# Rounding the attention values on VectorE into a small 16-bit buffer, where GpSimd rounded them in place

## The chip, the cores and the metric

The kernel runs on one core of a Trainium2 chip. The metric is the device time of one execution in microseconds (us). The engines of the core work at the same time, each through its own list of instructions, and wait for one another by semaphores: TensorE (PE) multiplies and transposes, VectorE (DVE), ScalarE (ACT) and GpSimd (POOL) do elementwise work, and SyncE (SP) starts the transfers.

## The reference

The whole program is one layer in three parts: cross attention of 256 latents to 4,096 context tokens (16 heads of 32), a self attention, and a feed-forward part. The change lies in the cross attention, whose queries, keys and values are quantized to 8-bit steps; the values have one scale for each channel, taken over all tokens:

```python
def _fq_sym(x, axis):
    s = jnp.max(jnp.abs(x), axis=axis, keepdims=True) / 127.0
    s = jnp.maximum(s, 1e-08)
    q = jnp.clip(jnp.round(x / s), -127.0, 127.0) * s
    return x + jax.lax.stop_gradient(q - x)
...
q = _fq_sym(q, axis=-1)
k = _fq_sym(k, axis=-1)
v = _fq_sym(v, axis=2)
attn = jnp.einsum('bhqd,bhkd->bhqk', q, k)
attn = jax.nn.softmax(attn.astype(jnp.float32), axis=-1)
attn = _fq_unsigned(attn, axis=-1)
out = jnp.einsum('bhqk,bhkd->bhqd', attn, v)
```

## The kernel before

The latents are two tiles of 128 queries (`QT`), so 16 heads make 32 units (`UNITS`), one for each head and tile. The heads stand in four groups of four (`G`), because the values of four heads fill 128 partitions. The keys are projected first (to about 125 us of the profile); then a loop over slots `s` = 0 to 33 runs the attention, and its order is written out by hand on each engine.

In a slot, PE computes the scores of unit `s` in four parts of 1,024 tokens (`scores`, line 588), turns the probabilities of units `s-1` and `s-2` (`turn_p`, line 599), multiplies them with the values (`values`, line 615), and computes an eighth of the values of a coming group (`project_values`, line 558). DVE scales each of the four score parts and takes its maximum (`scale_scores`, line 1036), makes the bias of the exponential (lines 1044 and 1049), stores two of the four turned probability parts (`store_pT`, line 1056), and writes 32 output columns (`store_out`, line 1067). ACT computes the exponential of a whole unit (line 1398), stores the other two turned parts (line 1405) and moves the projected values from PSUM to the SBUF buffer `v32` (line 1391). Turned blocks go through two PSUM banks in turn, so that a turn on PE waits until the block two turns back is stored.

The values of a group are in `v32` (128 partitions of 4,096 f32) before its first slot. For groups 0 to 3 the slots 1 and 2, 9 and 10, 17 and 18, 25 and 26 finish them (`values_turned_in` gives the group and `half`, 0 in the first of the two slots and 1 in the second):

- In the first slot DVE takes the last maxima (line 1005) between the first and second score part, and makes the scale and its inverse `vinv` (lines 1010 to 1012, semaphore `vscale`).
- POOL then rounds `v32` in place in four chunks of 1,024 (`SCW`): it multiplies by `vinv` and adds `MAGIC` (12582912), after which the low 16 bits of each f32 hold the rounded integer. Each chunk increments `vint`.
- PE turns the chunks (`turn_values`, line 569), two in each slot, out of `v_low`, a view of every other 16-bit element of `v32`, and DVE (line 1018) and ACT (line 1412) store them in `vI`. Each chunk that is turned increments `vtr`.
- ACT may overwrite a part of `v32` with values of the next group when the chunk is turned (`vtr`).

Of the kernel before, what the change touches and what calls it, by code (L numbers as in the profile page):

```python
# [9 lines left out]
BF16 = mybir.dt.bfloat16  # L10
F16 = mybir.dt.float16
I16 = mybir.dt.int16
# [4 lines left out]
P = 128  # L17
# [6 lines left out]
G = 4  # L24
# [21 lines left out]
def build(nc, x, ctxT, wk, wv, bk, bvT, wq, bq, wp, bp, wdq, wuq, wqr, wdkv, wuk, wkr, wuv, wo,  # L46
          wg, wu, wd, ident, identb, rotate, cosT, sinT, had, out):
    with ExitStack() as es:
# [50 lines left out]
        kT = at(o_kt, [H, STEPS, P], BF16)  # L99
        vI = at(o_vi, [32, P], BF16)  # L100
        wv16 = [at(o_wv + 2 * KC * D * part, [KC, D], F16) for part in range(2)]

        v_low = v32.bitcast(BF16).rearrange("p (t two) -> p two t", two=2)[:, 0, :]
        qT4 = at(o_qt, [H, N], BF16)
        o_all = at(o_oall, [QT, D])

# [364 lines left out]
        def _(pe):  # L471
# [92 lines left out]
            def turn_values(g, c):  # L564
                bank = turn_bank["v", g, c]
                free(bank)
                pe.wait_ge(vint, NCH * g + c + 1)
                for b in range(8):
                    last = pe.transpose(ps[:, bank, :].bitcast(BF16)[:, b * P:(b + 1) * P],
                                        v_low[:, c * SCW + b * P:c * SCW + (b + 1) * P], idb[:, :])  # L570
                last.then_inc(vtr, 1)
                read[bank] = (vsa if c % 2 else vsd, 2 * g + c // 2 + 1)

# [311 lines left out]
        def _(dve):  # L885
# [122 lines left out]
            def scale_values(g):  # L1008
                dve.wait_ge(vabs, STEPS * (g + 1))
                link(dve.tensor_reduce(sv[:, g:g + 1], vmax[:, :], AX, ALU.max))  # L1010
                link(dve.tensor_scalar(sv[:, g:g + 1], sv[:, g:g + 1], 1.0 / 127.0, 1e-8, ALU.mult, ALU.max))
                dve.reciprocal(vinv[:, g:g + 1], sv[:, g:g + 1]).then_inc(vscale, 1)  # L1012

            def store_values(g, c):
                dve.wait_ge(vtr, NCH * g + c + 1)
                if g:
                    dve.wait_ge(pv, NCH * SLOTS * g - (2 if c < 2 else 0))
                dve.tensor_copy(vI[:, 8 * c:8 * c + 8, :].rearrange("p a b -> p (a b)"),
                                ps[:, turn_bank["v", g, c], :].bitcast(I16)).then_inc(vsd, 1)

            def scale_scores(u, k):

                h, n = u // QT, u * NCH + k
                load = NCH * h + k
                dve.wait_ge(ld_skb[load % RING], 16 * (load // RING + 1))
                dve.wait_ge(scs, n + 1)
                if u < 2 and k == 0:
                    dve.wait_ge(s_qT, 4)
                    dve.wait_ge(skt, 1)
                if u >= 2:  # L1030
                    if k == 0:
                        dve.wait_ge(ex, u - 1)
                    elif k >= 2:
                        dve.wait_ge(tp, NCH * (u - 2) + 2 * (k - 1))
                i = ORDER[k]
                dve.tensor_tensor_reduce(  # L1036
                    sc[:, u % 2, i * SCW:(i + 1) * SCW],
                    ps[:, 2 * (n % 2):2 * (n % 2) + 2, :].rearrange("p a b -> p (a b)"),
                    skb[:, load % RING, :], 1.0, -3.0e38, ALU.mult, ALU.max,
                    smax[:, u % 2, k:k + 1]).then_inc(scu, 1)  # L1040
# [63 lines left out]
            for s in range(SLOT_END):  # L1104
                now = s < UNITS
                late = 0 <= s - 2 < UNITS
                group, half = values_turned_in(s)
                last = value_steps(s - 1)
                if s >= 3:
                    store_out(s - 3)  # L1110
                if now:
                    scale_scores(s, 0)
                if half == 0:
                    for g, j, _ in last[-2:]:
                        max_values(g, j)
                    scale_values(group)
                if now:
                    scale_scores(s, 1)
                if late:
                    store_pT(s - 2, 2)  # L1120
                if half == 1:
                    store_values(group, 2)
                if now:
                    scale_scores(s, 2)
                if late:
                    store_pT(s - 2, 3)
                if half == 0:
                    store_values(group, 0)
                if now:
                    scale_scores(s, 3)  # L1130
                    score_max(s)
                if s == 0:
                    for g, j, _ in value_steps(0)[:2]:
                        max_values(g, j)
                elif half != 0:
                    for g, j, _ in last:
                        max_values(g, j)
                if now:
                    exp_bias(s)
                if late and s % 2 == 0:  # L1140
                    out_scale((s - 2) // 2)
                if s == UNITS + 1:
                    prepare_output()
# [158 lines left out]
        @block.gpsimd  # L1302
        def _(pool):
            def bias_queries():
                pool.wait_ge(ld_bq, 16)
                pool.wait_ge(s_q32, 1)
                pool.tensor_tensor(q32, q32, bq_sb.unsqueeze(1).broadcast_to([P, QT, D]), ALU.add).then_inc(s_qa, 1)
                pool.wait_ge(s_qa, 1)
                pool.tensor_scalar(q32, q32, HD ** -0.5, 0.0, ALU.mult, ALU.add).then_inc(s_qs, 1)

            bias_queries()

            for g in range(G):
                pool.wait_ge(vscale, g + 1)
                for c in range(NCH):
                    part = slice(c * SCW, (c + 1) * SCW)
                    pool.tensor_scalar(v32[:, part], v32[:, part], vinv[:, g:g + 1], MAGIC, ALU.mult,  # L1317
                                       ALU.add).then_inc(vint, 1)

            for k in range(4):  # L1320
                pool.wait_ge(wdch, k + 1)
                pool.tensor_scalar(wd32[k], wd32[k], MAGIC + 1.0, MAGIC - 1.0, ALU.min, ALU.max).then_inc(wdclip, 1)
            for k in range(4):
                pool.wait_ge(wdclip, k + 1)
                pool.wait_ge(tern, 3 * (KC + (3 if k < 2 else 4)))
                pool.tensor_scalar(wdb[k], wd32[k], 1.0, -MAGIC, ALU.mult, ALU.add).then_inc(wdr, 1)

        @block.scalar
        def _(act):
# [55 lines left out]
            def store_projected_values(g, j, bank):  # L1385
                act.wait_ge(vproj, value_count(g, j))
                if g:
                    act.wait_ge(vtr, NCH * (g - 1) + j // 2 + 1)
                else:
                    act.wait_ge(kxu, 2 * STEPS)  # L1390
                act.activation(v32[:, j * TOK:(j + 1) * TOK], ps[:, bank, :], ACT.Identity,  # L1391
                               scale=unscale_v[:, j:j + 1], bias=bv_sb[:, g:g + 1]).then_inc(vevac, 1)
# [217 lines left out]
```

## Time and profile before

| | us |
|---|---|
| median of 3 runs (lowest, highest) | 637.82 (637.43, 638.33) |
| the profiled execution | 637.43 |
| its span, first to last instruction | 635.6 |
| PE busy | 546.7 (86%) |
| DVE busy | 483.3 (76%) |
| ACT busy | 372.1 (59%) |
| POOL busy | 36.9 (6%) |

The execution lasts 1.8 us longer than the span of its instructions. The shares are means over stages of different kinds. The loop over the slots takes from about 145 us to 388 us. In it PE, DVE and ACT are all close to full, so what counts there is the length of a slot and the wait that ends last in it. One slot can be read off the starts of ACT's exponentials (line 1398), of which there is one to a slot.

### The profile page before, as it was taken

The numbers are of one execution on the slowest core, as the hardware profiler recorded it, in microseconds if no ns is written. First come the engines' busy times: TensorE is split into PE (matmuls) and PEld (weight loads), VectorE is DVE, ScalarE is ACT, GpSimd is POOL, SyncE is SP. The second block draws the span as 40 slices with busy tenths as digits, with TensorE's granted clock in tenths as the row PEclk, the third lists the DMA queues.
The fourth block names the chain that finished last, engine by engine and source line by source line (L and its number), as shares of the span: only waits on it lengthen the run. The fifth ranks groups of instructions, "written<-read, shape, count | busy, mean of one in ns | idle before, by whom it ended". The sixth has DMA issues, their size and how long they took to land. (4 is left out here: it accounts for less than half of the span.)

```text
span 635.6 us, 10683 instructions
## 1 busy us (share of the span) xinstructions
PE 546.7 (86%) x4318; PEld 346.4 (55%) x4318; DVE 483.3 (76%) x880; ACT 372.1 (59%) x392; POOL 36.9 (6%) x30
## 2 busy tenths in 40 slices
PE   2899999997999899889977886799997999934787
PEld 1344555544556555555555664488884656611374
DVE  2599999957999899989997993202663895977795
ACT  5525564448889799979878784101126474562343
POOL 0200000002000200110020000000000000036000
PEclk9999999999999999999997665899999999985979
DMA  9523200053434434424542797000606605100000
GB/s 326 208 68 121 78 1 1 1 182 134 134 133 135 133 134 138 162 102 160 163 164 78 275 402 296 0 1 1 264 1 264 265 0 200 67 0 1 0 1 33
DMA packets 18896, 76.67 MB, mean 121 GB/s; under 512 B 1952, under 2 KB 3104, under 8 KB 16800
## 3 DMA queue, kind: packets, MB, share of 16 engines
q1 hardware_dynamic: 18848, 76.00, 33.1%
q8 instruction: 34, 0.56, 0.3%
q14 instruction: 14, 0.11, 0.1%
HBM read 75.20 MB, written 0.79 MB: 120 GB/s over the span
## 5 line engine op out<-in xcount | busy, mean ns | idle before, releaser
L1036 DVE CUSTOM_DVE_ANT_0 arena<-ps,arena 128x1024 f32<-128x1024 f32 x128 | 153.9, 1219 | 16.0 <-issue 9.4
L1398 ACT ACTIVATE arena<-arena,small 128x4096 int16<-128x4096 f32 x32 | 121.8, 3805 | 0.0
L599 PE MATMUL ps<-small,arena 128*128 128x128 bf16 x1024 | 88.3, 236 | 22.8 <-ACT arena L1398 14.8
L558 PE MATMUL ps<-arena 128*128 128x512 f16 x384 | 99.9, 380 | 0.0
L524 PE MATMUL ps<-arena 128*128 128x512 f16 x384 | 85.2, 379 | 1.0 <-DVE arena L967 0.9
L599 PEld LDWEIGHTS ps<-small,arena 128*128 128x128 bf16 x1024 | 65.6, 105 | 35.8 <-ACT arena L1398 17.2
L1405 ACT ACTIVATE arena<-ps 128x1024 bf16<-128x1024 int16 x64 | 65.5, 1024 | 31.1 <-PE ps L599 30.8
L731 PE MATMUL ps<-arena 128*128 128x256 f32 (+1 forms) x288 | 68.7, 398 | 0.7 <-ACT arena L1468 0.7
L731 PEld LDWEIGHTS ps<-arena 128*128 128x128 f32 x288 | 55.8, 194 | 11.8 <-issue 3.3
L524 PEld LDWEIGHTS ps<-arena 128*128 128x128 f16 x384 | 37.1, 98 | 43.3 <-issue 1.3
L615 PEld LDWEIGHTS ps<-arena 128*128 128x128 bf16 x1024 | 43.5, 99 | 29.4 <-issue 5.0
L558 PEld LDWEIGHTS ps<-arena 128*128 128x128 f16 x384 | 31.3, 98 | 33.1 <-issue 11.6
L615 PE MATMUL ps<-arena 128*128 128x32 bf16 x1024 | 46.3, 179 | 2.1 <-DVE arena L1056 1.0
L1370 ACT ACTIVATE arena<-arena,small 128x2048 f16<-128x2048 f32 x10 | 20.0, 2001 | 46.5 <-DVE small L950 41.4
L588 PE MATMUL ps<-arena 32*128 32x512 bf16 x256 | 40.0, 415 | 6.9 <-DVE small L1036 6.2
L1056 DVE CAST arena<-ps 128x1024 bf16<-128x1024 int16 x64 | 43.9, 686 | 2.4 <-PE ps L599 2.2
L1479 ACT ACTIVATE arena<-ps 128x512 f32<-128x512 f32 x13 | 7.8, 597 | 56.9 <-PE ps L731 56.9
L1170 DVE COPY arena<-ps 128x512 f32<-128x512 f32 x13 | 9.0, 692 | 37.6 <-PE ps L731 37.6
L1317 POOL TENSOR_SCALAR arena<-arena,small 128x1024 f32<-128x1024 f32 x16 | 17.7, 1123 | 287.5 <-DVE small L1012 287.5
L958 DVE SCALAR_TENSOR_TENSOR arena<-arena,small 128x2048 f16<-128x2048 f32 x10 | 23.5, 2351 | 13.4 <-ACT arena L1370 13.4
L1391 ACT ACTIVATE arena<-ps,small 128x512 f32<-128x512 f32 x32 | 24.7, 774 | 14.7 <-PE ps L558 10.4
L797 PE MATMUL ps<-arena 128*128 128x512 f32 x64 | 30.0, 594 | 0.0
(153 smaller groups left out, 750.6 us busy)
## 6 DMA issues: line engine op xcount, KB each, us to landing
arena<-key_scales SPq DMA_DIRECT2D x64, 512.0 KB, 4.7
arena<-in_ctxT SPq DMA_DIRECT2D x8, 1024.0 KB, 5.5
arena<-in_wg SPq DMA_DIRECT2D x1, 4096.0 KB, 12.0
arena<-in_wo SPq DMA_DIRECT2D x1, 4096.0 KB, 12.0
arena<-in_wu SPq DMA_DIRECT2D x1, 4096.0 KB, 22.0
arena<-in_wd SPq DMA_DIRECT2D x4, 1024.0 KB, 6.0
arena<-in_wuq SPq DMA_DIRECT2D x1, 3072.0 KB, 24.4
arena<-in_wkr SPq DMA_DIRECT2D x1, 2048.0 KB, 12.4
```

The source lines that it names most:

```text
L524: last = pe.matmul(ps[:, c, :], ctx16[cpart][:, k, tok], wk16[wpart][:, k, :], start=(k == 0 and i == 0), stop=(k == KC - 1 and i == 2))
L558: last = pe.matmul(ps[:, bank, :], wv16[wpart][:, k, g * P:(g + 1) * P], ctx16[cpart][:, k, tok], start=(k == 0 and i == 0), stop=(k == KC ...
L588: last = pe.matmul(ps[:, 2 * (n % 2) + a, :], qT4[row, h, t * P:(t + 1) * P], kT[row, h, 4 * r:4 * r + 4, :].rearrange("p a b -> p (a b)") ...
L599: last = pe.transpose(ps[:, bank, :].bitcast(BF16)[:, b * P:(b + 1) * P], p16[u % 2][:, (8 * q + b) * P:(8 * q + b + 1) * P].bitcast(BF16) ...
L615: last = pe.matmul(ps[:, 6, 0:HD], pT[:, b, :], vI[:, tile, r:r + HD], start=(b == 0), stop=(b == 31))
L731: last = pe.matmul(ps[:, n % 6, b * width:(b + 1) * width], lhs(k), rhs(k), start=(k == 0), stop=(k == kc - 1))
L797: pe.matmul(ps[:, 6 + t, :], oT2[:, h, t * P:(t + 1) * P], wo_sb[:, h, :], start=(h == 0), stop=(h == NH - 1)).then_inc(wo2, 1)
L1036: dve.tensor_tensor_reduce(sc[:, u % 2, i * SCW:(i + 1) * SCW], ps[:, 2 * (n % 2):2 * (n % 2) + 2, :].rearrange("p a b -> p (a b)"), skb[: ...
L1056: dve.tensor_copy(pT[:, 8 * q:8 * q + 8, :].rearrange("p a b -> p (a b)"), ps[:, turn_bank["p", u, q], :].bitcast(I16)).then_inc(tdve, 1)
L1391: act.activation(v32[:, j * TOK:(j + 1) * TOK], ps[:, bank, :], ACT.Identity, scale=unscale_v[:, j:j + 1], bias=bv_sb[:, g:g + 1]).then_in ...
L1398: act.activation(p16[u % 2], sc[:, u % 2, :], ACT.Exp, bias=ebias[:, u % 2:u % 2 + 1], scale=sq[:, i:i + 1], accum_out=rsum[:, u:u + 1]).t ...
L1405: act.activation(pT[:, 8 * q:8 * q + 8, :].rearrange("p a b -> p (a b)"), ps[:, turn_bank["p", u, q], :].bitcast(I16), ACT.Copy).then_inc( ...
```

## The change

POOL's four loops over the chunks are gone. DVE gets 16 instructions, one for each chunk, written by `round_values`: it multiplies a chunk of `v32` by `vinv` and writes it as int16 to `vb`, a buffer of two chunks in turn, and the conversion to int16 rounds. `vb` takes the 4,096 bytes of each partition at `o_vb`, which are free at that time. In the first slot of a group chunks 0 and 1 are rounded behind the second score part and chunk 2 behind the bias of the exponential; in the second slot chunk 3 is rounded behind the first score part. PE turns the chunks out of `vb`, whose elements are adjacent. ACT may overwrite `v32` once the chunk is rounded (`vint`) and no longer has to wait until it is turned.

```diff
-        v_low = v32.bitcast(BF16).rearrange("p (t two) -> p two t", two=2)[:, 0, :]
+        vb = at(o_vb, [2, SCW], I16)
@@ turn_values
                     last = pe.transpose(ps[:, bank, :].bitcast(BF16)[:, b * P:(b + 1) * P],
-                                        v_low[:, c * SCW + b * P:c * SCW + (b + 1) * P], idb[:, :])
+                                        vb[:, c % 2, b * P:(b + 1) * P].bitcast(BF16), idb[:, :])
@@ vector engine
+            def round_values(g, c):
+                n = NCH * g + c
+                if c == 0:
+                    dve.wait_ge(vscale, g + 1)
+                if n >= 2:
+                    dve.wait_ge(vtr, n - 1)
+                dve.tensor_scalar(vb[:, c % 2, :], v32[:, c * SCW:(c + 1) * SCW], vinv[:, g:g + 1], None,
+                                  ALU.mult).then_inc(vint, 1)
@@ vector engine, loop over the slots
                     scale_values(group)
+                if half == 1:
+                    round_values(group, 3)
                 if now:
                     scale_scores(s, 1)
+                if half == 0:
+                    round_values(group, 0)
+                    round_values(group, 1)
                 if late:
                     store_pT(s - 2, 2)
...
                 if now:
                     exp_bias(s)
+                if half == 0:
+                    round_values(group, 2)
@@ gpsimd
-            for g in range(G):
-                pool.wait_ge(vscale, g + 1)
-                for c in range(NCH):
-                    part = slice(c * SCW, (c + 1) * SCW)
-                    pool.tensor_scalar(v32[:, part], v32[:, part], vinv[:, g:g + 1], MAGIC, ALU.mult,
-                                       ALU.add).then_inc(vint, 1)
@@ scalar engine, store_projected_values
-                    act.wait_ge(vtr, NCH * (g - 1) + j // 2 + 1)
+                    act.wait_ge(vint, NCH * (g - 1) + j // 2 + 1)
```

The following rows are the order of DVE's instructions in slot 9, the first slot of group 1, from the inverse of the scale on. `ISA` is the custom instruction of `scale_scores`, of which the second row reads out the maximum; `CAST` is the storing of a turned block; `v_scales` and `v_turned` are the names of the semaphores `vscale` and `vtr`. Before:

```order
L1012 RECIPROCAL small<-small 128x1 [waits dve_chain]
L1036 ISA arena,small<-ps,arena 128x1024 [waits scores_psum,ld_skb2]
L1036 ISA small 128x1
L1056 CAST arena<-ps 128x1024 [waits pv_psum,p_turned]
L1036 ISA arena,small<-ps,arena 128x1024 [waits p_turned,scores_psum,ld_skb3]
L1036 ISA small 128x1
L1056 CAST arena<-ps 128x1024 [waits pv_psum,p_turned]
L1018 CAST arena<-ps 128x1024 [waits pv_psum,v_turned]
```

The same place on DVE in the changed kernel, where `scale_scores` is line 1044, `store_pT` line 1064 and the values' store line 1026:

```order
L1011 RECIPROCAL small<-small 128x1 [waits dve_chain]
L1044 ISA arena,small<-ps,arena 128x1024 [waits scores_psum,ld_skb2]
L1044 ISA small 128x1
L1019 TENSOR_SCALAR arena<-arena,small 128x1024 [waits v_turned,v_scales]
L1019 TENSOR_SCALAR arena<-arena,small 128x1024 [waits v_turned]
L1064 CAST arena<-ps 128x1024 [waits pv_psum,p_turned]
L1044 ISA arena,small<-ps,arena 128x1024 [waits p_turned,scores_psum,ld_skb3]
L1044 ISA small 128x1
L1064 CAST arena<-ps 128x1024 [waits pv_psum,p_turned]
L1026 CAST arena<-ps 128x1024 [waits pv_psum,v_turned]
```

Both stores of turned probabilities and everything behind them now stand behind two roundings.

The end of slot 9 and the start of slot 10 on DVE, from the bias on (line 1049), before:

```order
L1049 TENSOR_SCALAR small<-small 128x1 [waits max_done]
L1067 TENSOR_SCALAR arena<-ps,small 128x32 [waits pv_psum,sum_inverse]
L1036 ISA arena,small<-ps,arena 128x1024 [waits exp_done,scores_psum,ld_skb0]
L1036 ISA small 128x1
L1036 ISA arena,small<-ps,arena 128x1024 [waits scores_psum,ld_skb1]
L1036 ISA small 128x1
L1056 CAST arena<-ps 128x1024 [waits pv_psum,p_turned]
```

The same in the changed kernel, the bias now line 1057 and `store_out` line 1075:

```order
L1057 TENSOR_SCALAR small<-small 128x1 [waits max_done]
L1019 TENSOR_SCALAR arena<-arena,small 128x1024 [waits v_turned]
L1075 TENSOR_SCALAR arena<-ps,small 128x32 [waits pv_psum,sum_inverse]
L1044 ISA arena,small<-ps,arena 128x1024 [waits exp_done,scores_psum,ld_skb0]
L1044 ISA small 128x1
L1019 TENSOR_SCALAR arena<-arena,small 128x1024 [waits v_turned]
L1044 ISA arena,small<-ps,arena 128x1024 [waits scores_psum,ld_skb1]
L1044 ISA small 128x1
L1064 CAST arena<-ps 128x1024 [waits pv_psum,p_turned]
```

One rounding stands ahead of `store_out` and of the first score part of slot 10, and one between its first and second score part.

## Rows read from the trace of the kernel before

**Rows 1.** Busy time by stretch: slots 9, 10, 12 and 25, from exponential to exponential.
```profile
core 0: us, PE busy (x) PEld busy (x) DVE busy (x) ACT busy (x) POOL busy (x), PEclk, DMA share, GB/s
205.93:215.29 9.36, 7.41 (x101) 4.91 (x100) 8.57 (x21) 7.29 (x7) 4.42 (x4) 1.00 0.68 213
215.29:223.93 8.64, 7.93 (x103) 5.01 (x102) 7.29 (x16) 7.42 (x7) 0.00 (x0) 1.00 0.05 14
...
231.03:238.13 7.10, 6.62 (x86) 4.18 (x85) 7.03 (x16) 6.39 (x6) 0.00 (x0) 1.00 0.15 58
327.19:336.63 9.44, 6.51 (x77) 4.76 (x78) 7.61 (x19) 6.86 (x6) 4.41 (x4) 0.75 0.60 215
```
**Rows 2.** Timeline, an ordinary slot: start, length, instruction, idle time before it and releaser.
```profile
228.54 1.02 ACT L1405 ACTIVATE arena<-ps 128x1024 bf16<-128x1024 int16 x1 [0.71 <-PE ps L599]
...
230.26 1.23 DVE L1036 CUSTOM_DVE_ANT_0 arena<-ps,arena 128x1024 f32<-128x1024 f32 x1 [0.17 <-issue]
```

**Rows 3.** Timeline, slots 9 and 10, where the values of group 1 are finished.
```profile
207.53 1.23 DVE L1036 CUSTOM_DVE_ANT_0 arena<-ps,arena 128x1024 f32<-128x1024 f32 x1
...
207.67 4.42 POOL L1317 TENSOR_SCALAR arena<-arena,small 128x1024 f32<-128x1024 f32 x4 [55.16 <-DVE small L1012]
...
210.42 0.69 DVE L1056 CAST arena<-ps 128x1024 bf16<-128x1024 int16 x1
...
211.25 0.61 PE L599 MATMUL ps<-small,arena 128*128 128x128 bf16 x8 [0.65 <-DVE arena L1056]
...
211.90 1.02 ACT L1405 ACTIVATE arena<-ps 128x1024 bf16<-128x1024 int16 x1 [2.07 <-PE ps L599]
...
213.07 0.21 DVE L1049 TENSOR_SCALAR small<-small 128x1 f32<-128x1 f32 x1
213.20 0.24 DVE L1067 TENSOR_SCALAR arena<-ps,small 128x32 f32<-128x32 f32 x1
...
214.06 1.23 DVE L1036 CUSTOM_DVE_ANT_0 arena<-ps,arena 128x1024 f32<-128x1024 f32 x1 [0.62 <-issue]
...
217.09 0.45 PEld L599 LDWEIGHTS ps<-small,arena 128*128 128x128 bf16 x8 [0.79 <-DVE arena L1056]
```

**Rows 4.** Timeline, DVE in slots 1 and 2, where the values of group 0 are finished.
```profile
149.10 1.22 DVE L1036 CUSTOM_DVE_ANT_0 arena<-ps,arena 128x1024 f32<-128x1024 f32 x1
...
150.87 0.69 DVE L1018 CAST arena<-ps 128x1024 bf16<-128x1024 int16 x1 [0.54 <-PE ps L569]
...
152.92 0.21 DVE L1049 TENSOR_SCALAR small<-small 128x1 f32<-128x1 f32 x1
...
153.47 1.23 DVE L1036 CUSTOM_DVE_ANT_0 arena<-ps,arena 128x1024 f32<-128x1024 f32 x1 [0.33 <-PE ps L588]
```

**Rows 5.** Timeline, DVE: an operation on one f32 operand and its follower.
```profile
35.30 0.69 DVE L895 TENSOR_SCALAR arena<-arena 128x1024 bf16<-128x1024 f32 x1
35.91 1.28 DVE L967 SCALAR_TENSOR_TENSOR arena<-ps,small,arena 128x1024 f32<-128x1024 f32 x1
```

**Rows 6.** Groups by line and shape: count, busy us, mean ns of one, idle before.
```profile
L599 PE MATMUL ps<-small,arena 128*128 128x128 bf16 x1024 | 88.3, 236 | 22.8 <-ACT arena L1398 14.8 <-DVE arena L1056 5.3 <-ACT arena L1412 1.9
...
L997 DVE TENSOR_TENSOR arena<-arena,small 128x1024 int16<-128x1024 f32 x16 | 19.6, 1225 | 0.5
...
L569 PE MATMUL ps<-small,arena 128*128 128x128 bf16 x128 | 10.5, 229 | 0.0
...
L1188 DVE TENSOR_SCALAR arena<-arena,small 128x2048 f32<-128x2048 f32 x8 | 10.2, 1280 | 0.0
...
L1190 DVE TENSOR_SCALAR arena<-arena 128x2048 f32<-128x2048 f32 x8 | 9.8, 1219 | 0.0
```

**Rows 7.** Timeline, slots 25 and 26, where the values of group 3 are finished.
```profile
332.51 1.01 PE L599 MATMUL ps<-small,arena 128*128 128x128 bf16 x8 [1.01 <-DVE arena L1056]
...
336.36 1.23 DVE L1036 CUSTOM_DVE_ANT_0 arena<-ps,arena 128x1024 f32<-128x1024 f32 x1 [1.65 <-issue]
...
339.39 0.62 PE L599 MATMUL ps<-small,arena 128*128 128x128 bf16 x8 [1.14 <-DVE arena L1056]
```

## The prediction

> **What bounds the kernel now.** I read the busy time by stretch first, cut at the exponentials, because the shares of the whole span mix stages. An ordinary slot lasts 7.10 us, and PE, DVE and ACT are busy for 6.62, 7.03 and 6.39 us of it; PE's clock is full. The two slots in which the values of a group are finished last 9.36 and 8.64 us; only there does POOL work, for 4.42 us [rows 1]. The page doesn't name the engine that binds a slot, so I read the timeline next. In an ordinary slot ACT is idle for only 0.71 us, between the end of one exponential and the block that PE has then turned; DVE idles 0.17 us at one place [rows 2]. All three are nearly full there, and work added to any of them would show.
>
> In slot 9 the limit is plainer. ACT waits 2.07 us for PE's turned block, and PE had waited 0.65 us for DVE's store at line 1056, which started at 210.42 us [rows 3]. DVE itself has no idle time from 207.53 to 213.44 us. In slot 10 the turning of the next probability block waits 0.79 us for the same line [rows 3]. So **DVE sets the length of both slots**, and the change adds its work exactly there. POOL, whose work goes away, waited 55 us for its input and was waited for by nobody: it is not in the chain at all. Group 2 repeats group 1 (9.36 and 8.71 us).
>
> **The price of one rounding.** It reads 1,024 f32 from SBUF, with one scale per partition, and writes int16. No row shows this form. The nearest has the same size and input, bf16 output and constants in place of the scale: line 895, 0.69 us, and its follower starts 0.61 us after it [rows 5]. What counts in a full queue is this distance. A scale from memory costs more: line 1188, with one, takes 1,280 ns and line 1190, the same shape with constants, 1,219 [rows 6], so 0.06 us. I take **0.67 us**. The upper bound is an operation that writes int16 at one element per step: line 997, 1.225 us, with two inputs [rows 6]; I carry 1.20 as its distance. The lower bound is 0.61. I choose near the lower end because line 895 also narrows 32 bits to 16 and has one input, while line 997 has two.
>
> The Trainium skill (VectorE: DVE Perf Modes, "The TRN2 errata") gives 58 cycles plus half the elements for an operation of this kind, an estimate of 0.59 us here; by it the sum below would be 6.7 us instead of 7.8. It would put line 895 at 0.59 too, where the trace shows 0.61 to the follower and 0.69 for the operation, so the rows decide.
>
> **Groups 1 and 2, first slot.** Two roundings stand behind the score part that starts at 207.53 us. DVE has no gap there, so the store at 210.42 and PE's turn at 211.25, which needs the bank that it empties [rows 3], move by 2 x 0.67 = 1.34 us. ACT's block at 211.90 moves along; from it to the next exponential ACT works without a pause, so that exponential moves by 1.34 us too. The third rounding follows the bias (213.07) by 0.13 us and pushes `store_out`. DVE idled 0.62 us before 214.06 [rows 3], since PE's scores of the next slot come later; these move by 1.34 as well, to 215.40. `store_out` starts at 213.20 + 1.34 + 0.67 = 215.21 and takes 0.24, so DVE is ready at 215.45. This rounding is hidden but for **0.05 us**; the idle time is its cover, and without it it would cost 0.67.
>
> **Groups 1 and 2, second slot.** The fourth rounding stands between two score parts. The store behind the second part, and the turn at 217.09 that waits 0.79 us for it [rows 3], move by 0.67 us, and the next scores, which PE issues behind that turn, with them. From there PE is full to the end of the slot. Together a group costs 1.34 + 0.05 + 0.67 = **2.06 us**, twice 4.12.
>
> **Group 0.** In slot 1 there is no earlier unit whose probabilities would be stored. The third score part moves from 149.10 to 150.44 us and lets go of DVE 1.14 us later, at 151.58; the store that started at 150.87 now waits for it instead of for PE, behind which DVE had 0.54 us idle [rows 4]. That leaves 0.71 us. The bias moves from 152.92 to 153.63; 0.13 us and one rounding of 0.67 behind it the first score part of slot 2 can start at 154.43, not at 153.47 [rows 4]: 0.96 us. With the fourth rounding the group costs 0.96 + 0.67 = **1.63 us**.
>
> **Group 3.** No values are projected any more, PE has less to do, and its clock averages 0.75 of full over slot 25 [rows 1]. Yet PE waits 1.01 us for DVE's store in slot 25 and 1.14 us in slot 26 [rows 7], so the delays of 1.34 and 0.67 us come through; the third rounding disappears in 1.65 us of idle time [rows 7]. **2.01 us.**
>
> **The other edits.** Removing POOL's work gains nothing that I can find in a wait. Turning adjacent elements instead of every other one: a transpose of the values takes 229 ns, one of the adjacent probabilities 236 ns, a mean with slow-clock stretches in it [rows 6]; 0, between 0 and a gain of a few tenths. ACT's earlier permission (`vint` for `vtr`) ends no wait that the trace shows. DVE's new waits for `vtr` are on the chunk two back: the third rounding needs the first chunk turned, which PE does ahead of the turn at 211.25, and the fourth needs the second, turned later in slot 9. If one did bind, the score parts and stores would queue behind it, and through the banks PE.
>
> **Sum.** 1.63 + 4.12 + 2.01 = 7.76 us. After each pair the loop is again at its ordinary period and gives nothing back, and the stages behind the loop start later by the same amount. The profiled execution took 637.43 us, its span and 1.8 us around it, so 645.2 by its own time; the median of the runs is 0.4 us higher, so I forecast **645.6 us**. At 0.61 us a rounding the sum is 6.9 us.
>
> **Rivals.**
> (a) *int16 output at one element per step*, 1.20 us. The hidden rounding no longer fits: 3.6 + 0.58 for each of groups 1 and 2, 3.75 for group 0, 3.6 for group 3: 15.7 us, **653.5 us**. For it: the only int16 output from SBUF in the trace takes 1.225 us [rows 6]. Against: that one has two inputs. [...]
> (b) *PE's clock falls in groups 0 to 2.* PE's pauses around 211.25 us get longer by 1.3 us. In group 3, with longer pauses than these, the clock did fall: eight transposes took 1.01 us where 0.61 is usual [rows 7, 3]. The work between 211.25 and 214.06 us would take up to 2.8 us more in each group that it hits; one or two hit give **648.4 to 651.2 us**. Against: in slots 9 and 10 the clock is at 1.00 throughout [rows 1].
> (c) *Not slower.* The two slots could be held by the ring of PE and ACT through the banks, with DVE's lateness only apparent; DVE's roundings would then sit in idle time like the third one, and the time would be **637 to 638 us**. It would need 1.3 us of slack behind line 1056 in slot 9; the trace shows PE released by that line and ACT idle behind PE. It decides only if PE's wait for the bank were for something else.
> (d) *A faster kernel through less contention.* DVE and POOL work at once for 4.42 us in each group. If that slowed DVE, its instructions beside POOL would be longer; the score part at 207.53 takes 1.23 us beside POOL, the one at 230.26 takes 1.23 without [rows 3, 2]. A gain of 1% over four times 4.42 us is 0.2 us. The Trainium skill (GPSIMD Engine Reference, "Key points") says that the two share their way to SBUF when DVE runs in a two-port mode or with two SBUF inputs; the score parts are neither, so this trace does not contradict it.
>
> **How the numbers follow.** Forecast (643 to 647 us) 0.65; (a) 0.10; (b) 0.12; part of the delay absorbed by later slots, 640 to 643 us, 0.09; (c) 0.03; (d) 0.01. The range of 642.0 to 651.0 leaves out (a), (c), (d) and a part of the absorbed case, about 0.17. About 0.2%, or 1.3 us, is what a measurement of this kernel can tell from no change: slower 0.96, same 0.03, faster 0.01.
>
> **What would show it.** Right: the rounding at 0.75 us of its own or less, slots 9 and 17 at 10.7 us, slots 10 and 18 at 9.4 us, ordinary slots at 7.10, no idle time of DVE before the first score part of slot 10, and ACT's wait for the turned block in slot 9 at 3.4 us. Wrong: a rounding of 1.2 us (a); a clock below 1.00 in slots 1 to 18 (b); slot 9 unchanged at 9.4 us (c); a wait for line 569 ahead of a rounding.

## The result, and the profile after

The changed kernel takes 648.92 us (median of 4, 648.00 to 649.96), the kernel before 637.97 us (median of 4). The ratio is 1.0168, with a 95% interval of 1.0151 to 1.0185: 10.95 us slower, where 645.6 us and a loss of 7.8 had been forecast. The execution that was profiled took 650.03 us, just above that spread, so its trace shows a little more loss than the median.

Of the page after, the instruction counts and the clock first (the lines are the busy time by engine, the clock in 40 slices, and the rounding's row):

```profile
PE 553.9 (85%) x4318; PEld 349.3 (54%) x4318; DVE 493.6 (76%) x896; ACT 372.4 (57%) x392; POOL 19.2 (3%) x14
...
PEclk9899999997999899989996875899999999985979
...
L1019 DVE TENSOR_SCALAR arena<-arena,small 128x1024 int16<-128x1024 f32 x16 | 11.6, 748 | 0.0
```

The clock on the page before:

```profile
PEclk9999999999999999999997665899999999985979
```

DVE has 16 instructions and 10.3 us more, POOL 17.7 us less. Slices 10, 14 and 18, which hold the value slots of groups 0, 1 and 2, dip to 7, 8 and 8 tenths where the kernel before had 9. No idle time stands ahead of a rounding.

Busy time by stretch, in the columns of [rows 1]: the start, slots 1 and 2, 9 and 10, an ordinary slot, 17 and 18, 25 and 26, and two slots behind them:

```profile
20.00:40.00 20.00, 17.00 (x64) 7.74 (x63) 11.60 (x15) 8.09 (x7) 3.39 (x2) 0.91 0.42 141
148.08:158.36 10.28, 8.29 (x59) 5.07 (x58) 8.54 (x18) 7.52 (x6) 0.00 (x0) 0.67 0.61 201
158.36:168.10 9.74, 7.91 (x103) 4.99 (x102) 8.38 (x18) 7.40 (x7) 0.00 (x0) 1.00 0.02 8
210.70:221.83 11.13, 8.66 (x99) 5.58 (x98) 9.65 (x22) 7.45 (x7) 0.00 (x0) 0.85 0.54 186
221.83:232.03 10.20, 8.24 (x107) 5.20 (x105) 8.85 (x18) 7.40 (x7) 0.00 (x0) 1.00 0.01 4
232.03:239.13 7.10, 6.62 (x86) 4.19 (x85) 6.89 (x15) 6.39 (x6) 0.00 (x0) 1.00 0.69 222
274.63:285.88 11.25, 8.82 (x101) 5.65 (x100) 10.29 (x22) 7.41 (x7) 0.00 (x0) 0.85 0.54 184
285.88:295.45 9.57, 7.93 (x103) 5.00 (x102) 8.21 (x18) 7.42 (x8) 0.00 (x0) 1.00 0.02 7
338.05:348.81 10.76, 7.09 (x88) 5.29 (x88) 9.79 (x22) 6.86 (x6) 0.00 (x0) 0.68 0.54 188
348.81:359.20 10.39, 7.30 (x83) 5.08 (x80) 7.71 (x17) 6.86 (x6) 0.00 (x0) 0.62 0.03 10
359.20:365.62 6.42, 5.61 (x79) 3.85 (x77) 6.35 (x14) 5.71 (x5) 0.00 (x0) 0.82 0.52 161
365.62:372.05 6.43, 4.73 (x77) 3.14 (x75) 6.32 (x15) 5.72 (x5) 0.00 (x0) 1.00 0.97 361
```

The rows of the kernel before that [rows 1] lacks: the start, slot 1 and slot 26.

```profile
20.00:40.00 20.00, 17.00 (x74) 7.73 (x73) 12.96 (x17) 8.20 (x7) 3.40 (x2) 1.00 0.43 140
146.66:154.70 8.04, 5.56 (x59) 3.33 (x58) 6.99 (x17) 7.28 (x6) 4.42 (x4) 1.00 0.67 222
336.63:345.50 8.87, 6.89 (x91) 5.29 (x89) 7.26 (x16) 6.86 (x7) 0.00 (x0) 0.69 0.03 10
```

The ordinary slot is unchanged at 7.10 us. Inside the loop all the loss sits in the value slots: slot 9 has 11.13 us where [rows 1] has 9.36, slot 10 10.20 for 8.64. Slots 9 and 17 now run at 0.85 of the full clock. The stretch behind the last exponential takes 255.7 us in both traces, so nothing is lost or won behind the loop.

The span grew by 12.6 us (635.6 to 648.2). It splits as follows, each number a difference between starts of exponentials in the two traces:

| part | us |
|---|---|
| up to the first exponential (148.08 for 146.66) | +1.42 |
| slots 1 and 2 | +3.34 |
| slots 9 and 10 | +3.33 |
| slots 17 and 18 | +2.75 |
| slots 25 and 26 | +2.84 |
| the other slots | -1.09 |

The timeline of slot 9 answers to [rows 3]. `scale_scores` is line 1044 now, `store_pT` 1064, the rounding 1019, the turning of probabilities 598, ACT's store 1413:

```profile
212.30 1.22 DVE L1044 CUSTOM_DVE_ANT_0 arena<-ps,arena 128x1024 f32<-128x1024 f32 x1
...
213.45 1.41 DVE L1019 TENSOR_SCALAR arena<-arena,small 128x1024 int16<-128x1024 f32 x2
...
214.78 0.68 DVE L1064 CAST arena<-ps 128x1024 bf16<-128x1024 int16 x1
...
215.52 0.36 PE L614 MATMUL ps<-arena 128*128 128x32 bf16 x8 [0.79 <-DVE arena L1064]
...
217.35 0.61 PE L598 MATMUL ps<-small,arena 128*128 128x128 bf16 x8 [1.01 <-DVE arena L1064]
...
217.99 1.02 ACT L1413 ACTIVATE arena<-ps 128x1024 bf16<-128x1024 int16 x1 [3.39 <-PE ps L598]
...
218.96 1.01 PE L568 MATMUL ps<-small,arena 128*128 128x128 bf16 x8
...
221.50 1.23 DVE L1044 CUSTOM_DVE_ANT_0 arena<-ps,arena 128x1024 f32<-128x1024 f32 x1 [1.30 <-issue]
```

Two roundings take 1.33 us of the queue (213.45 to 214.78), 0.665 each. PE's turn comes 6.65 us after the slot's exponential; it was 5.32 (211.25 less 205.93), so 1.33 later. ACT waited 3.39 us for it. Up to here the trace does what the forecast said within 0.02 us. Then the eight transposes at 218.96 take 1.01 us, not 0.61: PE's clock has fallen to the lower of its two levels, 1.2 GHz, after pauses of 0.68, 0.79 and 1.01 us (the first of them is as long in the kernel before). The scores of slot 10, and DVE's first part behind them, come 1.3 us later than 1.34 us of delay would put them (221.50 for 220.17).

### The profile page after: what moved, and what is told of

Its sections match the earlier page's. It is cut to its first block and busy times, and to the rows that moved or that the text cites. A ratio compares the mean times of both kernels' runs of the same rounds, so it can differ in the third digit from the quotient of the medians.

```text
span 648.2 us, 10686 instructions
## 1 busy us (share of the span) xinstructions
PE 553.9 (85%) x4318; PEld 349.3 (54%) x4318; DVE 493.6 (76%) x896; ACT 372.4 (57%) x392; POOL 19.2 (3%) x14
## 5 line engine op out<-in xcount | busy, mean ns | idle before, releaser
L1044 DVE CUSTOM_DVE_ANT_0 arena<-ps,arena 128x1024 f32<-128x1024 f32 x128 | 154.2, 1219 | 16.3 <-issue 10.5
L557 PE MATMUL ps<-arena 128*128 128x512 f16 x384 | 102.0, 387 | 0.0
L523 PE MATMUL ps<-arena 128*128 128x512 f16 x384 | 86.3, 382 | 0.0
L1413 ACT ACTIVATE arena<-ps 128x1024 bf16<-128x1024 int16 x64 | 65.2, 1024 | 36.2 <-PE ps L598 35.9
L557 PEld LDWEIGHTS ps<-arena 128*128 128x128 f16 x384 | 31.7, 99 | 33.8 <-issue 12.6
L1399 ACT ACTIVATE arena<-ps,small 128x512 f32<-128x512 f32 x32 | 24.7, 774 | 15.0 <-PE ps L557 10.7
L1004 DVE TENSOR_REDUCE small<-arena 128x1 f32<-128x512 f32 x32 | 21.5, 678 | 4.8 <-ACT arena L1399 4.8
```

The source lines that it names most:

```text
L523: last = pe.matmul(ps[:, c, :], ctx16[cpart][:, k, tok], wk16[wpart][:, k, :], start=(k == 0 and i == 0), stop=(k == KC - 1 and i == 2))
L557: last = pe.matmul(ps[:, bank, :], wv16[wpart][:, k, g * P:(g + 1) * P], ctx16[cpart][:, k, tok], start=(k == 0 and i == 0), stop=(k == KC ...
L1044: dve.tensor_tensor_reduce(sc[:, u % 2, i * SCW:(i + 1) * SCW], ps[:, 2 * (n % 2):2 * (n % 2) + 2, :].rearrange("p a b -> p (a b)"), skb[: ...
L1413: act.activation(pT[:, 8 * q:8 * q + 8, :].rearrange("p a b -> p (a b)"), ps[:, turn_bank["p", u, q], :].bitcast(I16), ACT.Copy).then_inc( ...
```

## Experiments

### The other edits alone

GpSimd keeps the rounding; everything else of the change stays:

```diff
+                    if NCH * g + c >= 2:
+                        pool.wait_ge(vtr, NCH * g + c - 1)
+                    pool.tensor_scalar(vb[:, c % 2, :], v32[:, c * SCW:(c + 1) * SCW], vinv[:, g:g + 1], 0.0,
+                                       ALU.mult, ALU.add).then_inc(vint, 1)
```

> GpSimd still rounds, but with the change's other edits: it multiplies only, writes int16 into the same two-chunk buffer, waits for the turned chunk two back, TensorE turns adjacent elements, ScalarE waits for the rounding. Theory A (the whole loss is VectorE's added work and the granted clock that falls behind it; the other edits are free): 637.5 to 638.6 us, TensorE's clock at full in slots 1 to 18. Theory B (part of the 11 us comes from the buffer, the waits or the turned elements): 639.5 us or more, with a new wait ahead of the values' transposes.

Measured: 638.27 us against 637.67, ratio 1.000 (0.9987 to 1.0013). The buffer, the int16 form, the adjacent elements and ACT's earlier permission cost nothing that these runs can tell; they would show 0.8 us. A rounding still takes POOL 1.12 us. POOL now waits 10.7 us in all for the chunks two back to be turned, and that costs nothing:

```profile
L1317 POOL TENSOR_SCALAR arena<-arena,small 128x1024 int16<-128x1024 f32 x16 | 17.8, 1119 | 292.8 <-DVE small L1011 282.1 <-PE ps L568 10.7
```

One part of the expectation missed. Its profiled execution, of 639.86 us, has the clock at 0.67 in slot 1 and that slot at 10.28 us, exactly as the changed kernel's trace has, and the same late first exponential:

```profile
20.00:40.00 20.00, 17.00 (x64) 7.78 (x63) 11.57 (x15) 8.07 (x7) 3.39 (x2) 0.91 0.42 140
148.10:158.38 10.28, 8.31 (x59) 5.09 (x58) 6.53 (x15) 7.51 (x6) 4.46 (x4) 0.67 0.59 206
```

Slots 9 and 10 are at full clock, 9.36 and 8.66 us, as in the kernel before.

So part of slot 1's growth, and the 1.42 us ahead of it, need not be the change's.

### Only the roundings of chunks 2 and 3

```diff
+                if c in (2, 3):
+                    dve.tensor_scalar(vb[:, c % 2, :], v32[:, c * SCW:(c + 1) * SCW], vinv[:, g:g + 1], None,
+                                      ALU.mult).then_inc(vint, 1)
+                else:
+                    dve.sem_inc(vint, 1)
```

> The changed kernel with the roundings of chunks 0 and 1 left out (their semaphore still advances, stale chunks are turned, so the output is wrong). Only the rounding behind the bias and the one in the second slot stay. Theory A (priced by its place on VectorE's queue, clock falls because of the 1.3 us of pause that chunks 0 and 1 add in the first slot): each group costs only the fourth rounding, 0.67 us plus up to 0.05, so 640.5 to 641.3 us, clock at full in slots 1 to 10. Rival C (the clock falls as soon as any pause grows): 642.5 us or more with clock below 1.00 in the second slots.

Measured: 642.75 us, ratio 1.0075 (1.0057 to 1.0093), 1.5 us over the upper end of theory A. The stretches for slots 2, 9, 10 and 26:

```profile
155.34:166.11 10.77, 9.25 (x103) 5.63 (x102) 8.27 (x18) 7.41 (x7) 0.00 (x0) 0.84 0.08 32
208.69:218.05 9.36, 7.41 (x101) 4.91 (x100) 9.19 (x22) 7.29 (x8) 0.00 (x0) 1.00 0.62 210
218.05:227.35 9.30, 7.93 (x103) 5.00 (x102) 7.95 (x17) 7.41 (x7) 0.00 (x0) 1.00 0.04 16
...
340.56:351.13 10.57, 7.32 (x88) 5.21 (x86) 7.89 (x17) 6.84 (x6) 0.00 (x0) 0.63 0.03 8
```

Slots 9 and 10 are as theory A has them: the third rounding costs 0.00 (its cover is the idle time of DVE) and the fourth 0.66. But slot 2, at 0.84 of the clock, takes 10.77 us. The third rounding, less well covered there, moves its first score part by 0.24 us (7.05 us behind the exponential of slot 1, before 6.81), so 8.64 + 0.24 + 0.66 = 9.54 was due. Slot 26 takes 10.57 for 8.87 + 0.66. PE's pause ahead of the turn in slot 2, and the same one in slot 10:

```profile
158.05 0.62 PE L598 MATMUL ps<-small,arena 128*128 128x128 bf16 x8 [1.52 <-DVE arena L1067]
...
220.52 0.62 PE L598 MATMUL ps<-small,arena 128*128 128x128 bf16 x8 [1.29 <-DVE arena L1067]
```

Both were 0.62 us before. Behind the first the clock falls, behind the second it does not. So rival C is right in part: a longer pause in the second slot is enough for a fall in some places, though not in slots 10 and 18. The claim rests on one trace, and slot 26 varies without any edit too (see the kernel before, traced again, below).

### Only the roundings of chunks 0 and 1

The same edit with `c in (0, 1)`.

> The changed kernel with the roundings of chunks 2 and 3 left out (the semaphore still advances, stale chunks are turned, so the output is wrong). Theory A: slot 9 stays at 10.7 us with a full clock or 11.1 with the fall, slot 10 loses the 0.67 of the fourth rounding: 645 to 646.5 us. If the two doses simply add, this run's loss and that of the run with chunks 2 and 3 alone (5.1 us) make up the 11 us: 643.9 us.

Measured: 645.20 us (641.02 to 646.69, 8 runs), where the kernel before stood at 638.88 beside it; ratio 1.0082 (1.0054 to 1.0111). Three executions lie at 641.0 to 642.5 us, four at 646.2 to 646.7 and one between, so the doses can't be added from the medians, and that the median falls into the range expected by theory A is luck. The trace, of an execution of 642.46 us, is clearer. In slots 9 and 17 PE has the same work and the same three pauses, of 0.68, 0.79 and 1.01 us:

```profile
207.18:218.96 11.78, 9.16 (x101) 5.94 (x100) 9.52 (x21) 7.52 (x7) 0.00 (x0) 0.86 0.49 177
...
270.65:281.33 10.68, 7.58 (x101) 4.82 (x100) 9.96 (x23) 7.28 (x8) 0.00 (x0) 1.00 0.56 189
281.33:289.97 8.64, 7.93 (x103) 5.00 (x102) 7.29 (x16) 7.42 (x7) 0.00 (x0) 1.00 0.05 14
```

Slot 17 keeps its clock and lasts 10.68 us, 1.32 over 9.36: the price of two roundings. Slot 9 loses the clock behind the pause of 1.01 us and lasts 1.10 us more, where 11.1 us had been expected. Slot 18, without a fourth rounding and at full clock, is back at 8.64, so the rounding between its two score parts was the whole of its loss.

### TensorE kept busy in its waits

The changed kernel, with work repeated where PE waits. The results don't change.

```diff
-                for b in range(8):
+                for b in [*range(8)] * times:
                     last = pe.transpose(ps[:, bank, :].bitcast(BF16)[:, b * P:(b + 1) * P],
...
-                    turn_values(group, 2)
+                    turn_values(group, 2, 4)
...
-                    scores(s, 3)
+                    scores(s, 3, 2 if half == 0 else 1)
...
-                    turn_values(group, 0)
+                    turn_values(group, 0, 3)
```

> The changed kernel, with TensorE repeating work inside the waits: the first values' transposes of a slot pair 3 times instead of once, the third 4 times, and the fourth score part of the first slot twice. Results are the same. The repeats take 0.45 us each, in waits of 0.8 to 1.9 us. Theory A (about 3 us of the 11 are the clock, which falls in the pauses): clock at 1.00 in slots 1 to 18, slot 9 at 10.7 us where it is 11.13, slot 10 at 9.4 where it is 10.20, total 645 to 646.5 us. Rival D (the excess over the forecast is VectorE's queue, not the clock): 648.5 us or more, since repeats only take time.

Measured: 645.28 us (644.36 to 649.65) against 637.67, ratio 1.0137 (1.0096 to 1.0177). With more work on the engine the median is 3.6 us lower than the change's, though one of the four executions, at 649.65, gained nothing. Slots 1 and 2, 9 and 10, 25 and 26 (slots 17 and 18 repeat 9 and 10 exactly):

```profile
146.87:156.03 9.16, 6.68 (x77) 4.25 (x76) 8.66 (x18) 7.29 (x7) 0.00 (x0) 1.00 0.53 196
156.03:165.56 9.53, 9.27 (x127) 6.33 (x126) 8.19 (x18) 7.42 (x7) 0.00 (x0) 1.00 0.09 36
208.15:218.84 10.69, 8.70 (x119) 5.75 (x118) 10.45 (x22) 7.30 (x8) 0.00 (x0) 1.00 0.51 179
218.84:228.25 9.41, 9.27 (x127) 6.34 (x126) 8.15 (x18) 7.41 (x7) 0.00 (x0) 1.00 0.06 23
...
333.55:344.57 11.02, 7.88 (x106) 6.28 (x106) 10.06 (x22) 6.75 (x6) 0.00 (x0) 0.85 0.50 164
344.57:353.08 8.51, 6.58 (x115) 5.20 (x112) 7.87 (x17) 6.74 (x6) 0.00 (x0) 1.00 0.11 39
```

The clock is at 1.00 in the value slots of groups 0 to 2. The pair of group 1 costs 20.10 - 18.00 = 2.10 us; the forecast had 2.06. Rival D falls: in groups 1 and 2 the excess over the forecast goes when the clock stays up, with the same queue on DVE. Group 3 comes out lower than forecast, at 19.53 - 18.31 = 1.22 us, since here the clock is higher than in the kernel before (0.85 and 1.00 for 0.75 and 0.69).

### The roundings at other places

```diff
-                if half == 1:
-                    round_values(group, 3)
                 if now:
                     scale_scores(s, 1)
                 if half == 0:
                     round_values(group, 0)
-                    round_values(group, 1)
...
                     store_values(group, 2)
+                    round_values(group, 3)
...
                     store_values(group, 0)
+                    round_values(group, 1)
```

> The changed kernel with two roundings at other places of VectorE's queue: chunk 1 behind the store of the first turned values of the first slot, chunk 3 behind the store of the third in the second slot, where VectorE idles 0.54 us. By the rows: the turn in slot 9 moves by 0.67 instead of 1.34 us, the first score part of slot 10 by 1.39, the fourth rounding all but 0.13 us hidden: 1.5 us a group in place of 2.06, so 2.2 us less than the change, and less of the clock's fall on top: 644.5 to 646.5 us. If the place does not matter (VectorE's total busy time counts): 648.5 to 649.5 us.

Measured: 643.27 us (641.18 to 643.54), ratio 1.0077 (1.0058 to 1.0097). DVE does the same work as in the change, and the median is 5.65 us lower. That is the place of two roundings and the clock together: slots 9 and 10 are 10.02 and 9.26 us at full clock, 1.28 us over the kernel before, where I had worked out 1.5. The time was 1.2 us below the range that I gave.

```profile
209.81:219.83 10.02, 7.60 (x101) 4.85 (x100) 9.85 (x22) 7.29 (x8) 0.00 (x0) 1.00 0.54 182
219.83:229.09 9.26, 7.94 (x103) 5.01 (x102) 8.47 (x18) 7.42 (x8) 0.00 (x0) 1.00 0.09 31
```

### Each kernel once more

> The changed kernel once more, for a second trace. If the clock's fall behind the pauses of slot 9 and 17 belongs to the change, the averages of slots 9, 10, 17 and 18 fall below 1.00 again (0.85 in slots 9 and 17 so far) and these two pairs cost 2.7 to 3.4 us each over the kernel before. If slot 1's 0.67 is chance, as GpSimd's variant with the same 0.67 suggests, slots 1 and 2 can come out near 8.75 and 9.5 us. Time 647.5 to 650 us.

Measured: 648.73 us (647.85 to 649.96), ratio 1.0143 (1.0106 to 1.0180) to the kernel before, whose median beside it was 638.88 us. So the loss is 9.85 us here and 10.95 above; most of that difference comes from the kernel before, not from the change. The second trace of the change, of an execution of 649.96 us, repeats the first: slots 1 and 2 at 10.28 and 9.73, slots 9 and 10 at 11.13 and 10.20, slots 17 and 18 at 11.26 and 9.57 us. Slot 1 came out as in the first trace, so the kernel before was traced again:

> The kernel before once more, for a second trace. Three traces so far (the change, its repeat, and GpSimd's int16 variant) have TensorE's clock at 0.91 between 20 and 40 us, the first exponential 1.4 us later and slot 1 at 10.28 us with a clock of 0.67; five others have not. If that is chance of the execution, this kernel shows it too in executions near 640 us, and slot 1 is 8.04 us only in those near 637.5. If it belonged to the change, this kernel would never show it and stay at 637 to 638.5 us.

Measured: 639.01 us, ten executions from 637.69 to 643.46, beside 639.02 for the same kernel's other executions. The profiled one took 643.32 us, and shows what chance does to this kernel without any edit:

```profile
20.00:40.00 20.00, 17.00 (x56) 7.14 (x55) 11.66 (x15) 8.26 (x7) 3.39 (x2) 0.83 0.41 140
149.40:158.63 9.23, 7.06 (x59) 4.53 (x58) 6.73 (x15) 7.41 (x7) 4.41 (x4) 0.82 0.64 223
```

The first exponential starts at 149.40 and not at 146.66, slot 1 lasts 9.23 us, not 8.04, and slot 26 9.48, not 8.87; slots 9, 10, 17 and 18 stay at full clock and within 0.1 us. PE's matmuls behind a wait of 3.00 us, in the first trace of the kernel before and in this one:

```profile
26.45 0.49 PE L485 MATMUL ps<-small 128*128 128x128 f32 x2 [3.00 <-ACT arena L1363]
```

```profile
27.51 0.80 PE L485 MATMUL ps<-small 128*128 128x128 f32 x2 [3.00 <-ACT arena L1363]
```

Behind the same wait they take 0.49 us in one and 0.80 in the other, where the clock is low. But this wait already ends 1.06 us later: the sixteen matmuls ahead of it (line 499) take 9.42 us, not 8.43. So the late start of 2.74 us is made partly ahead of the wait and partly behind it; what makes the first part is open.

The exact pattern of the change (0.91, then 10.28 us) did not show here, but it did in the GpSimd variant and in the one with the stores moved ahead, neither of which has a rounding on DVE; the run with PE kept busy, which has them all, started at 146.87 us with the clock at 1.00. So the 1.42 us, and a part of slot 1, come without the change too. How large that part is in its median stays open: both of its traces are of executions near 650 us.

### The stores moved ahead

The kernel before, its own POOL rounding, with DVE's order changed in the value slots:

```diff
+                if late and half == 1:
+                    store_pT(s - 2, 2)
                 if now:
                     scale_scores(s, 1)
-                if late:
+                if late and half != 1:
                     store_pT(s - 2, 2)
+                if late and half == 0:
+                    store_pT(s - 2, 3)
...
-                if late:
+                if late and half != 0:
                     store_pT(s - 2, 3)
```

> The kernel before (GpSimd rounds), with VectorE's stores of turned probabilities moved ahead in the value slots: in the first slot the second store stands right behind the first, ahead of the third score part; in the second slot the first store stands ahead of the second score part. Theory (VectorE's queue ahead of these stores sets both slots): the turn at 211.25 us comes 0.61 us sooner and the one at 217.09 by 0.62, so 1.2 us less a group, 4.9 us in all, 632.8 us. Rival E (the slots are held by VectorE's total work, whatever its order): 637.7 us, within 1 us.

Measured: 635.83 us (631.19 to 636.89, 8 runs) against 638.88, ratio 0.9930 (0.9899 to 0.9961). Slots 9 and 10 are now 8.55 and 8.25 us for 9.36 and 8.64, the 1.2 us a pair that the theory gives, and rival E falls. The total fell short of the 4.9 us. In the profiled execution the pairs of groups 1 to 3 won 1.20, 1.27 and 1.61 us, but the first exponential came 1.67 us late and slots 1 and 2 took 18.51 us for 16.68, with the clock low at the start and in slot 1. The 4.9 us also counted four whole pairs, though slot 1 has no store to move. That the other executions (631.19 to 636.89 us) differ by the same falls is likely, not shown.

```profile
148.33:158.61 10.28, 8.31 (x58) 5.10 (x58) 6.52 (x15) 7.52 (x7) 4.41 (x4) 0.67 0.61 206
209.42:217.97 8.55, 7.41 (x101) 5.01 (x100) 8.38 (x19) 7.29 (x8) 4.42 (x4) 1.00 0.59 193
217.97:226.22 8.25, 7.76 (x103) 5.01 (x102) 7.29 (x17) 7.31 (x7) 0.00 (x0) 1.00 0.16 57
```

The same order with the roundings on DVE at their better places:

> The roundings on VectorE at the better places, with the stores moved ahead as well: chunk 0 still stands ahead of both stores. By the theory 1.2 us a group less than the placed version's 643.3 us: 638.5 us, no better than the kernel before; rival E: 643.3 us.

Measured: 641.34 us (638.29 to 643.38) against 638.88, ratio 1.0042 (1.0018 to 1.0066). Slots 9 and 10 are 9.71 and 9.17 us, only 0.40 us less than without the stores ahead, where I expected 1.2. The trace shows what binds in slot 9 instead, a wait that the version without the stores ahead does not have:

```profile
213.53 0.61 PE L568 MATMUL ps<-small,arena 128*128 128x128 bf16 x8 [0.96 <-DVE arena L1019]
...
214.17 1.02 ACT L1423 ACTIVATE arena<-ps 128x1024 bf16<-128x1024 int16 x1 [0.71 <-PE ps L568]
```

The turned probabilities come 5.48 us after the exponential, not 6.63, but the rounding of chunk 1, which stands behind the third score part and the values' store, is now the last thing that PE and ACT wait for. Moving a store ahead pays only until the next instruction in the queue binds.

### A version that beats both

The stores moved ahead, and PE's longest pauses in slots 1 and 25 filled:

```diff
-                    scores(s, 2)
+                    scores(s, 2, 4 if s in (1, 25) else 1)
```

> The version of the kernel before with the stores moved ahead (its loop measured 1.2 us shorter in each pair of value slots), with TensorE repeating the third score part of slots 1 and 25 four times instead of once, 1.3 us of work inside pauses of 1.8 and 1.5 us. If the clock's fall in those slots comes from the pauses: slot 1 below 8.5 us with the clock at 1.00 also in executions that start late, slot 25 at 8.5 or less, total 631 to 633 us in most executions, against 635.8 without the repeats. If the repeats only cost: 636 us or more.

Measured: 632.72 us (630.51 to 633.51, 6 runs) against 639.02, ratio 0.9873 (0.9836 to 0.9909): the lowest median of all, and with a narrow spread. Its interval just touches that of the version without the repeats (0.9899 to 0.9961), so the step between the two is likely, not certain. Its profiled execution also starts late (148.49 us, the clock 0.91 from 20 to 40 us), yet slot 1 keeps its clock and lasts 8.04 us where the version without the repeats had 10.28. The repeats there take 0.65 us, half of what I had reckoned, and cut PE's pause from 1.82 to 1.17 us. Slot 1, slots 25 and 26:

```profile
148.49:156.53 8.04, 6.21 (x63) 3.50 (x60) 7.00 (x17) 7.28 (x6) 4.40 (x4) 1.00 0.64 237
...
326.18:334.49 8.31, 6.03 (x94) 4.28 (x94) 8.14 (x19) 6.74 (x6) 4.40 (x4) 1.00 0.57 201
334.49:342.07 7.58, 5.40 (x91) 3.93 (x88) 7.01 (x16) 6.64 (x7) 0.00 (x0) 1.00 0.16 60
```

## Why the prediction was right, and where it was not

The direction and the range held; the size was too small by 3.3 us, because one of its steps missed. With 648.92 us the time lies outside the 643 to 647 us that had the chance of 0.65, and where rival (b) had put it.

- **What binds.** Confirmed. The ordinary slot stayed at 7.10 us, and PE's turn moved by what was put ahead of line 1056. The order alone, with no work added, won 1.2 us a pair.
- **The price of one rounding.** 0.67 us forecast, 0.665 measured between starts; one lasts 0.75. Rival (a), at 1.20, falls. The estimate from the cycle table of the Trainium skill (VectorE: DVE Perf Modes, "The TRN2 errata") was 0.59, so the measured 0.665 decides. The Trainium skill (VectorE: DVE Perf Modes, "What auto-detection actually checks") lets an instruction use both ports, at two elements per cycle, when its single source and its destination are in SBUF and their outermost dimensions are even; the trace agrees for an int16 output of 1,024 elements, with 0.75 us where line 997, with two inputs, takes 1.225.
- **First slot.** 1.34 us, and 1.32 to 1.33 measured wherever the clock stayed up. The third rounding was to show by 0.05 us; it cost 0.00 in slot 9 where it stood alone. In the change DVE idles 1.30 us ahead of the first score part of slot 10, where no idle time had been forecast: PE, at the low clock, is later than the rounding.
- **Second slot.** 0.67 us; 0.66 measured with chunks 2 and 3 alone.
- **Group 0.** 1.63 us forecast, 9.16 + 9.53 - 16.68 = 2.01 with PE kept busy. The repeats themselves may be a part of the 0.4 us; that was not separated. The change's own traces have 3.34, but the kernel before varies here as well, by 1.45 us between its two traces.
- **The step that failed: PE's full clock in groups 0 to 2.** The main sum assumed it, and rival (b), with a chance of 0.12, said that it falls and named 648.4 to 651.2 us. It is what happened, in slots 9 and 17 in both traces of the change. Against the run with PE kept busy it costs 1.23 us in the pair of group 1 (0.44 in slot 9, 0.79 in slot 10) and 0.72 in that of group 2, where I had put up to 2.8 us. So that 648.92 us falls into the range of (b) is partly luck: its price for a fall was too high, and the late start, slot 1 and group 3, which it left out, made up for it. I leaned on the clock's 1.00 in slots 9 and 10 before. That row shows that pauses of 0.68, 0.65 and 0.62 us were harmless there; it does not show how near they were to harm, and slot 25 had shown the harm behind 1.01 us in the same trace.
- **Group 3.** 2.01 us forecast, 2.84 measured, of which 0.6 us can be chance: the second trace of the kernel before has slot 26 at 9.48 us, not 8.87. Slots 27 to 31 behind it won 1.1 us back: three of them last 6.42 or 6.43 us, at a mean clock of 0.77 to 1.00, where the trace before has 6.99 to 7.00 at 0.50 to 0.76. The step "after each pair the loop gives nothing back" holds for groups 0 to 2 only.
- **Sum.** With the clock kept up, the change costs 645.28 - 637.67 = 7.6 us, for 7.76 forecast. That the two are so close is partly luck: by its trace groups 0 to 3 cost 2.01, 2.10, 2.03 and 1.22 us, for 1.63, 2.06, 2.06 and 2.01, so two misses cancel. The remaining 3.3 us of the 10.95 go with the clock, about 2 of them in groups 1 and 2 (1.23 + 0.72), which repeat in both traces; the rest lies at the start and in groups 0 and 3, where the kernel before varies by itself. The split is rough: the interval of the run with PE kept busy (ratio 1.0096 to 1.0177) means 6.1 to 11.3 us, and it rests on the slots of its trace more than on its median.
- **The other edits.** Free within 0.8 us, as forecast (ratio 1.000).
- **Rivals (c) and (d).** Fallen: slot 9 grew, with PE's turn released by DVE's store after 1.01 us, and DVE got no faster when POOL stopped (a score part takes 1,219 ns on average in both kernels).

## What to carry to other kernels

An instruction added to a full queue costs its distance to the next one only if someone waits behind it: the same 16 roundings cost 11 us or 5.6, by their places and the clock that went with them. Moving work off an engine that nobody waits for onto the one that others wait for lost here in either place, though each rounding got shorter (0.67 us for 1.12). When a change lengthens the pauses of TensorE, price the clock as a likely second cost, above all where the same trace already has a fall in a similar stretch; repeating harmless work in the pause shows what it costs, and can be worth keeping.

## What the runs showed that was not expected

- The same pause can keep the clock or lose it: 10.68 and 11.78 us for the same work in slots 17 and 9 of one execution. Nor does the length of the longest pause decide: in the change the turns of slots 2 and 10 wait 1.74 and 1.87 us and both slots stay at 1.00, while 1.01 us in slot 9 and, in another run, 1.52 us in slot 2 are followed by a fall. What does decide, these runs do not show.
- The unchanged kernel starts its loop at 146.66 or 149.40 us, with the clock high or low behind the same wait of 3.00 us, and its executions last from 637.0 to 643.5 us.
- With 0.65 us of repeated matmuls ahead of one pause of slot 1, that slot kept its clock after a late start (8.04 for 10.28 us, one trace each).
